# Issuing four bulk loads earlier in a hand-scheduled attention and feed-forward kernel: the three weight matrices and the last block of value rows

## The chip, the cores and the metric

The kernel runs on one core of a Trainium2 chip. The metric is the device time of one execution in microseconds (us), taken over several runs; lower is better.

## What is computed

The input x is 16 units of 64 rows by 256 columns, and ctx has the same shape. The reference does two blocks, each with a gated residual:

```python
x = x + tanh(g_xattn) * xattn(layernorm(x), ctx, ctx, gamma)   # 8 heads of 8 rows, softmax over 256 columns
x = x + tanh(g_ffn)   * ffn(layernorm(x))                      # per unit: 64 tokens of 256, inner width 1024
# ffn: 8-bit activations, ternary weights w_gate, w_up, w_down (1024 x 256 each)
#      h = silu(gate) * up; h = rms_norm(h) * ln_weight; down(h)
```

A ternary weight is round(w / mean|w|), cut to -1, 0, 1, so each matrix has to be loaded whole, summed in magnitude, rounded and cut before the first gate, up or down product can run.

## The kernel before, in words

The 1024 tokens are 8 tiles (t = 0 to 7) of 128 tokens; a tile is one group of 8 rows (one head) of all 16 units. For attention each tile has 16 items, one per unit, so there are 128 items in all (TOTAL), 16 per tile (PER).

The order of everything is written out by hand. Every engine (PE, ACT, DVE, POOL, and SP, which only issues DMAs) walks through the same list of steps, n = 0 to 239, and at each step does what tables of step numbers assign to it. There is no other scheduler. An engine executes its instructions strictly in this order and waits at semaphores, so a step number fixes the position of a piece of work on its engine relative to the rest, not its time.

Item n is scored for its maximum at step n (`score_for_max`, L1231: two matmuls, which need the "stack" of the item's tile), DVE takes the maxima (`reduce`, L966), POOL splits them in two parts (`split_maxima`, L570), PE transposes them (L1241), ACT casts them (`cast_maxima`, L750), and SP writes them with a small DMA into two rows of the stack of queries (`shift_rows`, L357 and L361, six steps after the end of a group of 8 items). At step n + 20 (LAG) item n is scored again with its maximum subtracted (`score`, L1251), ACT takes the exponential (`exp`, L741), and from step n + 26 groups of four items are multiplied with the values (`values`, L1265).

A stack is a pair of SBUF tiles, `qs` and `ks`, with three buffers (tile t uses buffer t % 3). It is built by a detour through DRAM: three bf16 parts of the queries and keys are computed, written to scratch (`k_to_dram` L309 and L310, `q_to_dram` L305, in runs of 512 B), and read back as 72 rows of 8 KB, once for qs (L319) and once for ks (L314), 576 KB each. SP issues the stack of tile 1 at step 2, and of tiles 2 to 7 at the steps 23, 41, 48, 67, 83 and 96 (STACK_AT); item 16t needs the stack of tile t. Parts of tiles 2 and 3 go out at step 4, of 4 and 5 at step 31, of 6 and 7 at step 42 (`parts_to_dram`).

Two kinds of bulk load stand beside this. SP issues `load_values` (L400) on its queue: the values vt of tile 0, of tile 1 and of tiles 2 to 7 (128, 128 and 768 KB) at the three steps of VALUES_AT. POOL copies them into padded buffers (`fill_values`, L541), first for tiles 0, 1 and 2 at the steps 9, 16 and 37 (FILL_AT). ACT issues `load_weight` (L733) on its own queue, at the end of the three steps of WEIGHT_AT: gate, up and down weights, 1024 KB each, into wf. At the steps 34, 46 and 49 (ABS_AT) ACT waits for the matrix and sums its magnitudes (`sum_weight`, L762). After step 52 the means exist, and at 54, 55 and 65 ACT rounds (L767), and at 52, 63 and 79 POOL cuts (L647, L649). The first gate and up products of the feed-forward part come at step 72.

The SP queue appears in the profile as q1, the ACT queue as q10. Both are served by the same 16 DMA engines.

SP's order around the change is: vt of tile 0 (step 1), x and ctx of tiles 4 and 5 and the stack of tile 1 (step 2), parts (step 4), vt of tile 1 (step 6), `shift_rows` and x and ctx of tiles 6 and 7 (step 10), `shift_rows` (14), `shift_rows` (22), stack of tile 2 (23), vt of tiles 2 to 7 (27), `shift_rows` (30), parts (31).

ACT's order: at step 0 two casts (L705) of the parts of tiles 2 and 3; from step 20 on one exponential per step, with casts between them.

Of the kernel before, what the change touches and what calls it, by code (L numbers as in the profile page):

```python
# [96 lines left out]
PARTS_AT = [4, 31, 42]  # L97
LOAD_AT = [0, 2, 10]
GATES_AT = 7
VALUES_AT = [1, 6, 27]  # L100
WEIGHT_AT = [22, 34, 40]
ABS_AT = [34, 46, 49]
ROUND_AT = [54, 55, 65]
CUT_AT = [52, 63, 79]
# [58 lines left out]
def build(nc, xh_d, kh_d, vt_d, gates_d, wg_d, wu_d, wd_d, lnw_d, scr_q, scr_k, scr_o, scr_i, out_d):  # L163
    ctx = ExitStack()
    with ctx:
# [132 lines left out]
        def _(sp):  # L298
# [27 lines left out]
            def next_stack(t):  # L326
                buf = t % STACKS
                wait_parts(t)
                if t >= STACKS:
                    sp.wait_ge(scored, PER * (t - STACKS + 1))  # L330
                    sp.dma_start(qs[KROWS:KROWS + 2, buf, :], qs[KROWS + 2:KROWS + 4, buf, :]).then_inc(stack_in[buf], DMA)
                else:
                    sp.wait_ge(k_ones, t + 1)
                    sp.wait_ge(q_zero, t + 1)
                load_queries(t)
                load_keys(t, 0, SPAN, stack_in[buf])
# [60 lines left out]
            def load_values(at):  # L397
                lo, hi = CHUNKS[at]
                each = KC * UNITS * DH
                sp.dma_start(vt[:, lo:hi, :, :, :].rearrange("p j c u d -> p (j c u d)"),  # L400
                             vt_d[:, lo * each:hi * each]).then_inc(vt_in[at], DMA)
# [22 lines left out]
            for n in range(STEPS):  # L424
# [7 lines left out]
                if n in STACK_AT:  # L432
                    next_stack(1 + STACK_AT.index(n))
                if n in VALUES_AT:
                    load_values(VALUES_AT.index(n))
                for r in range(2):
# [265 lines left out]
        def _(act):  # L702
# [29 lines left out]
            def load_weight(n):  # L732
                act.dma_start(wf[:, n, :], (wg_d, wu_d, wd_d)[n]).then_inc(w_in[n], DMA)  # L733
# [107 lines left out]
            for n in range(STEPS):  # L841
# [30 lines left out]
                if n == GATES_AT:  # L872
                    act.wait_ge(gate_in, DMA)
                    nc.scalar.activation(tg[:, :], gates[:, 0:2], ACT.Tanh).then_inc(tanhed, 1)
                if n in WEIGHT_AT:
                    load_weight(WEIGHT_AT.index(n))
                if n == NORM_W_AT:
# [535 lines left out]
```

## Time and profile before

| | us |
|---|---|
| median of 3 runs | 212.23 |
| lowest and highest run | 210.62 and 213.17 |
| the profiled execution | 210.62 |
| its span, first to last instruction | 208.7 |

The span is what the trace covers; the 1.9 us around it are start and end of the program. Times in the trace count from the start of the span. "PE" is the matmul engine, DVE, ACT and POOL the vector, scalar and general engines; "SPq" and "ACTq" rows are issues of DMAs on the queues of these engines. An entry "[5.67 <-DMA ks<-scr_k]" at the end of a row means that the engine stood idle for 5.67 us before it and that the end of that DMA released it.

### The profile page before, as it was taken

Reading aid. Unit: us, or ns where it says so; the run is one execution under the profiler, and the core shown is the slowest. Engines: PE = TensorE matmul, PEld = TensorE weight load, DVE = VectorE, ACT = ScalarE, POOL = GpSimd, SP = SyncE. Lnnn points to the kernel's source line nnn. Section 1 sums busy time; section 2 is a strip of 40 time slices with the busy share of each in tenths; the row PEclk is TensorE's granted clock in tenths of the full one; section 3 lists DMA queues with packets and bytes.
Section 4 is the critical chain, followed back from the end, with each engine's and each line's share of the span. In section 5 each row is a group of like instructions: output and inputs, shape, how many; then the busy total and the mean of one; then the engine's idle time right before and its main releaser. Section 6 shows DMA issues by size and latency. Waiting matters only on the chain. (4 is left out here: it accounts for less than half of the span.)

```text
span 208.7 us, 3851 instructions
## 1 busy us (share of the span) xinstructions
PE 143.3 (69%) x1260; PEld 81.7 (39%) x1260; DVE 150.0 (72%) x280; ACT 134.8 (65%) x261; POOL 133.7 (64%) x260
## 2 busy tenths in 40 slices
PE   0017287578719849879887998998977886645343
PEld 0014054354415525344453564654543434332221
DVE  7979879566606817759899987999927344689981
ACT  4431126869929955875788769879778985365420
POOL 5896949765310438877989786889886879821010
PEclk9999859999957976999999999999999999968555
DMA  5589886998993642571163257120120200000001
GB/s 135 174 249 280 223 231 152 270 371 262 291 274 107 185 124 86 158 195 32 33 181 100 60 121 191 35 77 27 34 79 26 62 25 0 27 0 0 0 30 50
DMA packets 20784, 25.86 MB, mean 124 GB/s; under 512 B 4482, under 2 KB 18050, under 8 KB 19362
## 3 DMA queue, kind: packets, MB, share of 16 engines
q1 hardware_dynamic: 20020, 21.36, 37.0%
q10 hardware_dynamic: 744, 4.26, 6.0%
q8 instruction: 10, 0.16, 0.3%
q14 instruction: 10, 0.08, 0.1%
HBM read 18.20 MB, written 7.19 MB: 122 GB/s over the span
## 5 line engine op out<-in xcount | busy, mean ns | idle before, releaser
L966 DVE TENSOR_REDUCE mx<-sr 128x2 f32<-128x512 f32 x128 | 81.3, 680 | 23.5 <-PE sr L1231 23.2
L741 ACT ACTIVATE pr<-sr 128x512 f32<-128x512 f32 x128 | 71.2, 603 | 11.0 <-PE sr L1251 10.3
L1231 PE MATMUL sr<-ks,qs 128*128 128x256 bf16 x256 | 51.4, 297 | 28.8 <-DMA qs<-scr_q 14.8
L1251 PE MATMUL sr<-qs,ks 128*128 128x256 bf16 x256 | 50.2, 284 | 8.3 <-DMA qs<-mp 4.0
L1231 PEld LDWEIGHTS sr<-ks,qs 128*128 128x128 bf16 x256 | 23.2, 105 | 48.4 <-issue 19.1
L1265 PE MATMUL ob<-pr,vw 128*32 128x256 f32 x512 | 35.5, 396 | 3.0 <-ACT pr L741 2.6
L1251 PEld LDWEIGHTS sr<-qs,ks 128*128 128x128 bf16 x256 | 23.2, 102 | 18.0 <-DMA qs<-mp 4.7
L1265 PEld LDWEIGHTS ob<-pr,vw 128*32 128x32 f32 x512 | 13.7, 112 | 16.5 <-ACT pr L741 6.9
L1305 PE MATMUL sr<-wt,xt 128*128 128x512 bf16 x64 | 16.8, 394 | 0.0
L1339 PE MATMUL sr<-wt,ht 128*128 128x256 bf16 x64 | 10.9, 324 | 7.7 <-ACT ht L823 3.7
L623 POOL TENSOR_TENSOR wf<-wf,lnw 128x1024 f32<-128x1024 f32 x6 | 14.1, 2355 | 1.7 <-DVE wf L1053 1.7
L791 ACT ACTIVATE kh<-sr,ghs 128x512 f32<-128x512 f32 x16 | 10.9, 685 | 5.7 <-PE sr L1305 5.5
L647 POOL TENSOR_SCALAR wf<-wf 128x2048 f32<-128x2048 f32 x3 | 5.7, 1892 | 12.9 <-ACT wf L767 12.7
L1043 DVE SCALAR_TENSOR_TENSOR kh<-kh,sr 128x512 f32<-128x512 f32 x16 | 10.8, 677 | 3.9 <-ACT kh L791 3.7
L541 POOL TENSOR_SCALAR vw<-vt,cx 128x128 f32<-128x128 f32 x16 | 9.6, 612 | 4.5 <-DMA vt<-in_vt 4.4
L750 ACT ACTIVATE mp<-sr 32x128 bf16<-32x128 bf16 (+1 forms) x18 | 4.6, 257 | 11.7 <-DMA qs<-mp 7.5
L1053 DVE TENSOR_TENSOR wf<-sr,kh 128x512 f32<-128x512 f32 x16 | 11.1, 691 | 0.6
L1339 PEld LDWEIGHTS sr<-wt,ht 128*128 128x128 bf16 x64 | 6.6, 111 | 11.2 <-issue 5.2
L816 ACT ACTIVATE yi<-wf 128x1024 bf16<-128x1024 f32 x6 | 6.4, 1063 | 5.4 <-POOL wf L636 5.4
L642 POOL TENSOR_TENSOR rh<-vh,mhalf 128x1 f32<-128x1 f32 x2 | 1.1, 560 | 13.5 <-DVE vh L1089 13.5
L757 ACT ACTIVATE osb<-ob 128x256 f32<-128x256 f32 x16 | 6.2, 389 | 5.4 <-PE ob L1265 5.2
L1124 DVE TENSOR_REDUCE ym<-wf 128x1 f32<-128x1024 f32 x6 | 7.2, 1206 | 2.6 <-POOL wf L623 2.6
(118 smaller groups left out, 234.7 us busy)
## 6 DMA issues: line engine op xcount, KB each, us to landing
qs<-scr_q SPq DMA_DIRECT2D x7, 576.0 KB
ks<-scr_k SPq DMA_DIRECT2D x7, 576.0 KB
scr_o<-osb SPq DMA_DIRECT2D x14, 128.0 KB, 4.1
scr_k<-kp SPq DMA_DIRECT2D x8, 192.0 KB, 7.2
scr_q<-qp SPq DMA_DIRECT2D x8, 192.0 KB, 6.8
scr_k<-kp SPq DMA_DIRECT2D x8, 128.0 KB, 7.5
wf<-in_wg ACTq DMA_DIRECT2D x1, 1024.0 KB, 11.9
wf<-in_wu ACTq DMA_DIRECT2D x1, 1024.0 KB, 6.5
```

The costliest lines, as they stand in the source:

```text
L541: nc.gpsimd.tensor_scalar(vw[:, t % VBUFS, a, :, :, 16 * a:16 * a + 8], src, cx[:, :], None, ALU.mult).then_inc(v_filled, 1)
L623: nc.gpsimd.tensor_tensor(y[:, t % 2, :], z[:, t % 2, :], lnw[:, :], ALU.mult).then_inc(y_done, 1)
L741: nc.scalar.activation(pr[:, b % PR_BUFS, m % 4, :], bank("score", m)[:, :], ACT.Exp, scale=float(DH) ** -0.5).then_inc(exp_done, 1)
L791: nc.scalar.activation(th[:, h, :], bank("gate", (t, h))[:, :], ACT.Tanh, scale=ghs[:, t:t + 1]).then_inc(tanh_done, 1)
L966: nc.vector.tensor_reduce(mx[:, h % 2, 2 * at:2 * at + 2], bank("max", n)[:, :].rearrange("p (c n) -> p c n", c=KC), axis=AX.X, op=ALU.max ...
L1043: nc.vector.scalar_tensor_tensor(out=th[:, h, :], in0=th[:, h, :], scalar=1.0, in1=gate[:, :], op0=ALU.add, op1=ALU.mult).then_inc(z_half, 1)
L1053: nc.vector.tensor_tensor(z[:, t % 2, half], up[:, :], th[:, h, :], ALU.mult).then_inc(z_done, 1)
L1231: mm = nc.tensor.matmul(bank("max", n)[:, c * COLS:(c + 1) * COLS], qs[:, t % STACKS, at:at + P], ks[:, t % STACKS, u * COLS:(u + 1) * COL ...
L1251: mm = nc.tensor.matmul(bank("score", m)[:, c * COLS:(c + 1) * COLS], ks[:, t % STACKS, at:at + P], qs[:, t % STACKS, u * COLS:(u + 1) * C ...
L1265: mm = nc.tensor.matmul(ob[32 * g:32 * g + 32, r, :], vw[:, t % VBUFS, a, c, 4 * r + g, :], pr[:, b % PR_BUFS, g, c * COLS:(c + 1) * COLS] ...
L1305: mm = nc.tensor.matmul(bank(kind, (t, h))[:, :], xt[:, c, :], w[:, c, h * 512:(h + 1) * 512], start=(c == 0), stop=(c == KC - 1))
L1339: mm = nc.tensor.matmul(bank("down", t)[:, 0:COLS], ht[:, c, :], wdt[:, c, :], start=(c == 0), stop=(c == IC - 1))
```

## The change

Two tables of step numbers change. The values of tiles 2 to 7 are issued at step 15 instead of 27, which puts them ahead of `shift_rows` at step 22 and of the stack of tile 2 at step 23 on SP's queue. The gate, up and down weights are issued at the steps 0, 20 and 26 instead of 22, 34 and 40. When they are consumed does not change.

```diff
-VALUES_AT = [1, 6, 27]
-WEIGHT_AT = [22, 34, 40]
+VALUES_AT = [1, 6, 15]
+WEIGHT_AT = [0, 20, 26]
 ABS_AT = [34, 46, 49]
```

## Rows read from the trace of the kernel before

**Rows 1.** The page: busy shares, then slices of 5.2 us in tenths (clock and DMA)

```profile
PE 143.3 (69%) x1260; PEld 81.7 (39%) x1260; DVE 150.0 (72%) x280; ACT 134.8 (65%) x261; POOL 133.7 (64%) x260
...
PEclk9999859999957976999999999999999999968555
DMA  5589886998993642571163257120120200000001
```

**Rows 2.** Waits: engine, line, waited for; us in total, times, longest us

```profile
DVE mx L966 <- PE sr L1231: 23.2, 23, 5.9
...
PE sr L1231 <- DMA ks<-scr_k: 12.9, 4, 5.7
...
POOL vw L541 <- DMA vt<-in_vt: 4.4, 2, 2.6
```

**Rows 3.** Timeline of PE: start us, us, instructions, [idle before <-releaser]

```profile
26.49 2.32 PE L1231 MATMUL sr<-ks,qs 128*128 128x256 bf16 x10 [4.47 <-DMA ks<-scr_k]
...
37.09 0.39 PE L1251 MATMUL sr<-qs,ks 128*128 128x256 bf16 x2
...
41.77 0.39 PE L1231 MATMUL sr<-ks,qs 128*128 128x256 bf16 x2 [1.87 <-DMA ks<-scr_k]
...
44.49 0.39 PE L1231 MATMUL sr<-ks,qs 128*128 128x256 bf16 x2
...
55.61 0.38 PE L1251 MATMUL sr<-qs,ks 128*128 128x256 bf16 x2
61.66 0.61 PE L1231 MATMUL sr<-ks,qs 128*128 128x256 bf16 x2 [5.67 <-DMA ks<-scr_k]
...
65.74 0.39 PE L1231 MATMUL sr<-ks,qs 128*128 128x256 bf16 x2
```

**Rows 4.** Timeline of SP's queue: start us, us of issuing, line

```profile
17.35 0.78 SPq L319 DMA_DIRECT2D qs<-scr_q  x1
...
30.01 1.21 SPq L357 DMA_DIRECT2D qs<-mp  x2
31.39 0.88 SPq L319 DMA_DIRECT2D qs<-scr_q  x1
...
33.17 0.51 SPq L400 DMA_DIRECT2D vt<-in_vt  x1
...
50.17 0.82 SPq L319 DMA_DIRECT2D qs<-scr_q  x1
...
85.82 0.81 SPq L319 DMA_DIRECT2D qs<-scr_q  x1
```

**Rows 5.** Timeline of ACT and its queue

```profile
13.99 0.63 ACT L705 ACTIVATE qp<-qf 128x512 bf16<-128x512 bf16 x1 [2.08 <-POOL qf L484]
...
29.91 0.60 ACT L741 ACTIVATE pr<-sr 128x512 f32<-128x512 f32 x1 [0.34 <-PE sr L1251]
...
36.08 1.09 ACT L741 ACTIVATE pr<-sr 128x512 f32<-128x512 f32 x2
...
45.54 1.91 ACT L762 ACTIVATE wt<-wf 128x2048 bf16<-128x2048 f32 x1 [1.22 <-DMA wf<-in_wg]
```

**Rows 6.** Windows: busy us of each engine (x), granted PE clock, DMA share, GB/s

```profile
17.35:26.50 9.15, 3.32 (x24) 1.69 (x22) 7.81 (x14) 1.05 (x3) 7.04 (x19) 0.88 0.91 248
...
31.50:33.50 2.00, 1.19 (x10) 0.72 (x9) 1.93 (x6) 0.53 (x1) 1.80 (x4) 1.00 0.34 65
...
42.00:50.00 8.00, 6.21 (x67) 3.75 (x65) 4.63 (x8) 5.90 (x12) 4.36 (x7) 1.00 1.03 363
...
52.00:61.70 9.70, 4.03 (x46) 2.26 (x39) 3.49 (x6) 6.34 (x12) 2.48 (x5) 0.83 0.91 278
...
90.00:92.00 2.00, 1.76 (x14) 1.30 (x15) 1.22 (x2) 1.95 (x6) 1.83 (x5) 1.00 0.76 197
...
94.00:96.00 2.00, 1.65 (x14) 0.82 (x11) 1.88 (x4) 0.81 (x2) 1.26 (x4) 1.00 0.03 7
```

**Rows 7.** DMA view of 36 to 50 us: queue, packets, MB, share of 16 engines

```profile
q10 hardware_dynamic: 288, 2.10, 40.0%
```

**Rows 8.** DMA issues, whole span: KB each, us from issue to landing

```profile
wf<-in_wg ACTq DMA_DIRECT2D x1, 1024.0 KB, 11.9
wf<-in_wu ACTq DMA_DIRECT2D x1, 1024.0 KB, 6.5
wf<-in_wd ACTq DMA_DIRECT2D x1, 1024.0 KB, 10.3
```

## The prediction

> **What bounds the kernel now.** I read the page first. No engine is above 72% [rows 1], so something makes them wait. The row of DMA tenths says where: 8, 9 and 9 in slices up to about 62 us, and rarely above 6 after 80 us. The view of waits names the victim: DVE's row of maxima waits 23.2 us for the matmuls of L1231, and these in turn wait for DMAs [rows 2]. The timeline of PE gives the places [rows 3]. Item 16 starts at 26.49 after 4.47 us of idling, item 32 at 41.77 after 1.87, item 48 at 61.66 after 5.67; each is released by the stack of its tile. I call the two later starts A (41.77) and B (61.66). These three holes are 12 of the 23.2 us. From 80 us on no load is late, DVE and ACT have plenty queued, and a shift of B simply moves the end by as much. So the change has to be judged by what it does to B.
>
> How B comes about: SP issues the fourth stack (tile 3) at step 41, at 50.17 [rows 4], that is 8.4 us after A, and it lands 11.5 us later, at 61.66. The work itself would have reached item 48 at about 56 (the last matmuls before the hole end at 55.99 [rows 3]). So B = A + 8.4 + 11.5 = A + 19.9, as long as the stack is the later of the two. The DMA side of these 11.5 us is shared: the down weights are issued at 50.94 and land 10.3 us later, at 61.2 [rows 8], so they travel beside the stack the whole way.
>
> **The change part by part.**
>
> Nothing is added or removed: the four DMAs have the same bytes, they only move in time. On ACT and SP an issue takes 0.4 to 0.5 us wherever it stands (the value load took 0.51 [rows 4]), so I cost the issuing itself at nothing.
>
> (a) Gate weights at step 0. On ACT they stand behind the two casts of step 0, so they go out at about 14.0 [rows 5] instead of 33.6. From then to the landing of the stack of tile 1 (26.5) the engines are 0.91 busy at 248 GB/s [rows 6]; there is no hole to hide in beyond that 0.09. What does 1 MB cost? Upper bound: 1.05 MB at 248 GB/s, 4.2 us. Lower bound: q10 moved 2.10 MB in 40.0% of 14 us, 5.6 us [rows 7], so 2.8 us for one matrix, less 9% of 12.5 us of free engine time (1.1), which leaves 1.7. I take 3.0, near the cost by engine time, since the packets of 8 KB were measured beside a crowded queue there too. Item 16 then starts at 29.5. Everything up to step 23 stands behind it, so the exponential of step 20 (29.91 [rows 5]) and the issue of the stack of tile 2 (31.39 [rows 4]) come 3 us later as well.
>
> (b) Values at step 15, up weights at step 20, down weights at step 26. Before, the engines had run dry when the stack of tile 2 was issued: 0.34 busy, 65 GB/s from 31.5 to 33.5 [rows 6]. The stack then shared only with the gate weights, and landed at 41.77. After, the values (0.79 MB) go out at about 33.0 ahead of it on the same queue, the up weights at about 33.0 on the other, and the down weights after step 26, at about 39 (36.1 [rows 5] plus 3). The old backlog is through at about 34.6. Values and up weights are 1.84 MB; at the 363 GB/s of 42 to 50 us, a stretch with the same mixture [rows 6], they need 5.1 us, to 39.7. Then stack and down weights travel together, 1.18 + 1.05 MB, which is just what the stretch 52.0 to 61.7 carried: 9.7 us, of which 1 to 1.5 us are a start that is hidden here because the queue never runs empty. I take 8.3 us. A comes out at 34.6 + 5.1 + 8.3 = 48.0, that is +6.2. Bounds: 2.23 MB at 363 GB/s and (a) at its lower bound give 44.8 (+3.0); the full 9.7 us and (a) at its upper bound give 50.6 (+8.8).
>
> The small DMA of `shift_rows` at step 22 now stands behind the values. Item 8 needs it at step 28, which PE reached at 37.09 [rows 3], so at 40.1 now; values land at about 39.7. If it is late by a microsecond, the hole at A swallows it. In the other direction POOL's wait for the values (part of 4.4 us [rows 2]) goes; POOL is off the path here, so this is worth nothing.
>
> (c) From A to B. ACT no longer waits 1.22 us for the gate weights at step 34 [rows 5]; that exponential and the cast of maxima that SP waits for come sooner, so step 41 is 7.2 us behind A instead of 8.4. Against this the clock: after the hole at B it was at its lower level, 1.2 GHz (a tenths digit of 5, then 7 [rows 1]), and three steps with one group of values took 65.74 - 61.66 = 4.08 us against 44.49 - 41.77 = 2.72 at 2.4 GHz after the short hole at A [rows 3]. That is 1.4 us, which now falls behind A, whose hole has about 5 us. So SP issues the stack of tile 3 at 48.0 + 7.2 + 1.4 = 56.6.
>
> Now it travels alone. The row for that is the stack of tile 5, issued at 85.82 [rows 4], which was through by 94.0 (197 GB/s at 90 to 92, and 7 GB/s from 94 on [rows 6]): 8.2 us instead of 11.5. B is 56.6 + 8.2 = 64.8. The work itself would be there at A + 14.2 - 1.2 + 1.4 = 62.4, so the hole at B shrinks from 5.7 to 2.4 us. At that length the clock did not fall at the old A (1.87 us), so the 1.4 us that followed the old B are saved: effective B 63.4, +1.7.
>
> The Trainium skill, DMA: Bandwidth & Descriptors, section on the semaphore increment of 16, says that a copy is split over the largest number of engines up to 16 that divides the slowest dimensions of both patterns; for the stack, 24 and 72, that is 12. The 0.76 busy of the lone stack agrees with 12 of 16. By this a lone stack cannot go faster however free the rest is, and a quarter of each weight matrix rides on engines that the stack does not use. Its section with rules for kernel authors advises to issue a DMA early, compute, and wait late; taken alone that makes the change a gain, and I carry this as a rival below.
>
> (d) After B. The steps up to 52 have their weights long before; the means, rounding and cutting are tied to steps, not to landings. The DMAs of sums and inverses stand behind the same stacks in the same order. I cost this at nothing; it would cost something only if the order on a queue changed, and after step 27 it does not.
>
> Sum: +1.7, rounded to +1.8 for a slightly later item 8. On the profiled execution that is 210.62 + 1.8 = 212.4; the profiled run is the lowest of three, and on the median it is 212.23 + 1.8 = 214.0. A measurement of this kernel can tell about 1% (2.1 us) from no change, so the likeliest case sits just inside "same". Its own range is -0.2 to +4.0.
>
> **The rivals.**
>
> R1, faster: the stretch behind A gives back more than A loses. A loses 6.2 only if the down weights take their full share ahead of the stack of tile 2. If they lag (the gate weights had to be finished after the stack last time: it landed at 41.77, they at 45.5 [rows 8], with issues at 31.4 and 33.6) and the dry stretch from 31.5 to 33.5 is filled with useful bytes, A is at about 44 (+2.2). Then B = 44 + 7.2 + 8.2 = 59.4, with no loss of clock at A, and the end moves by -2.3, with the saved clock at B by about -3: 209.5 on the median. It decides at A below 46.3. For it: the mechanism of "issue early, wait late", two real waits removed. Against it: 0.91 busy at the time of (a), so the bytes come before the stack and not in holes.
>
> R2, clearly slower: the stack of tile 3 isn't quicker without the down weights. The parts of tiles 4 and 5, 1 MB in runs of 512 B, are issued at step 31 behind the stack of tile 2 and only flow after A. I have them through 4.5 us after A, 4 us before the stack of tile 3 is issued. If the queues are still full then, that stack needs 11.5 us again, the clock is lost in both holes, and the end moves by 1.8 + 3.3 + 1.0 = +6.1, less a little for a hole that overlaps: 218 on the median. It decides from a backlog of more than 4 us at 56 us. For it: three loads pushed ahead of that queue. Against it: the total of bytes up to B has not grown.
>
> R3, nothing: B is set by the sum of bytes, and this is the same. All three matrices land before B in either version. Within 0.5 us of no change: 212.2.
>
> **How the numbers follow.** Forecast 0.43, R1 0.22, R2 0.20, R3 0.15. Of the forecast's case somewhat under half lies above +2.1, so slower by over 1% is 0.20 + 0.19 = 0.39; of R1 three quarters lie below -2.1, so faster by over 1% is 0.17; the rest, 0.44, is within 1%. The range goes from R1 (209.5) to R2 (218.0), with under 0.1 left out at either end.
>
> **What would show it right or wrong.** Right: PE's idle before item 16 grows by 3 us; item 32 starts near 48 with 5 us of idling, released by the stack; the wait of L762 is gone; item 48 starts between 62.5 and 65.5 with a hole under 3 us and the clock at its upper level behind it; the windows between 31 and 36 us show DMA above 0.85. Wrong: item 16 not moved (then (a) is free), item 32 before 46 (R1), or a hole of over 5 us before item 48 (R2). If the time from item 48 to the end differs by more than 1 us, step (d) is wrong.

## The result

The changed kernel takes 219.69 us (median of 4 runs, 219.08 to 220.95) against 212.7 us (4 runs, 210.62 to 213.26) for the kernel before. The ratio is 1.0354, with a 95% interval of 1.027 to 1.044: slower, by about 7 us. The forecast was 214.0 us (+1.8) with a range up to 218.0: the direction was right, the loss is about four times the forecast one, and the range was missed.

A second measurement of the same program (run h2) has a median of 219.65 against 213.42, with runs from 214.7 to 222.8. The ratios here and in the table compare only the fast executions of both kernels, in h2 three of ten (214.7 to 216.06), and give 1.011 there, while the medians of all executions give 1.033 in the first measurement and 1.029 in h2. So the change makes the kernel slower in both, but the size lies between 1.1 and 3.5%, depending on the measurement and on how one counts.

The execution profiled below took 220.53 us (span 218.7), one of the longer ones; the one profiled in h2 took 214.7 (span 212.9), the shortest of its ten. The page of after, against [rows 1]:

```profile
PE 147.9 (68%) x1252; PEld 84.0 (38%) x1260; DVE 150.5 (69%) x280; ACT 135.2 (62%) x261; POOL 134.0 (61%) x260
...
PEclk9999658596997698599999999999999998899555
DMA  5699878997168164257117216311111210000001
```

The engines have the same work as before; PE's busy time is 4.6 us longer with more time at the lower clock. The DMA row has changed its shape: the 9s, which reached to slice 12 before, are followed by a 1, a 6 and an 8 in the slices of 55 to 71 us. The DMA engines were empty for a while, and then busy again.

The timeline of PE, the rows that answer to [rows 3]:

```profile
30.42 2.32 PE L1231 MATMUL sr<-ks,qs 128*128 128x256 bf16 x10 [8.42 <-DMA ks<-scr_k]
...
39.71 0.61 PE L1251 MATMUL sr<-qs,ks 128*128 128x256 bf16 x2 [3.55 <-DMA qs<-mp]
...
51.94 0.61 PE L1231 MATMUL sr<-ks,qs 128*128 128x256 bf16 x2 [4.07 <-DMA ks<-scr_k]
...
70.04 0.61 PE L1231 MATMUL sr<-ks,qs 128*128 128x256 bf16 x2 [4.38 <-DMA ks<-scr_k]
```

Item 16 starts at 30.42 instead of 26.49, item 32 at 51.94 instead of 41.77, item 48 at 70.04 instead of 61.66. All three are still released by the stack of their tile. Between items 16 and 32 is a new hole of 3.55 us, released by qs<-mp: these are the rows of maxima that `shift_rows` writes, here for item 4, at step 24.

SP's queue and ACT's queue, against [rows 4, 5]:

```profile
21.05 3.33 SPq L310 DMA_DIRECT2D scr_k<-kp  x1
24.47 3.21 SPq L305 DMA_DIRECT2D scr_q<-qp  x2
27.72 2.71 SPq L400 DMA_DIRECT2D vt<-in_vt  x1
...
34.15 0.40 SPq L400 DMA_DIRECT2D vt<-in_vt  x1
...
35.97 1.39 SPq L319 DMA_DIRECT2D qs<-scr_q  x1
...
59.82 0.82 SPq L319 DMA_DIRECT2D qs<-scr_q  x1
```

```profile
14.39 0.39 ACTq L733 DMA_DIRECT2D wf<-in_wg  x1
...
33.65 0.34 ACTq L733 DMA_DIRECT2D wf<-in_wu  x1
...
42.07 0.33 ACTq L733 DMA_DIRECT2D wf<-in_wd  x1
```

The gate weights go out at 14.39, the up weights at 33.65, the values at 34.15, the stack of tile 2 at 35.97. The down weights go out at 42.07, 3 us later than I had them, because step 26 stood behind the hole. SP stood 9.3 us in three issues between 21.05 and 30.43, and was free again when item 16 started. In the trace of before it was held in the same place, for a shorter time, and also free again (26.29) when item 16 started (26.49):

```profile
23.02 3.27 SPq L400 DMA_DIRECT2D vt<-in_vt  x1
```

The up weights and values of after, KB and us from issue to landing:

```profile
wf<-in_wu ACTq DMA_DIRECT2D x1, 1024.0 KB, 10.5
vt<-in_vt SPq DMA_DIRECT2D x1, 768.0 KB, 10.3
```

Both bulk loads are down at about 44.4, then the stack needs until 51.9, 16.0 us after its issue (10.4 before). Windows of after (columns as in [rows 6]): the start of the early loads, the time until they are down, the time until the stack is down, both together, and the stretch in which the DMA engines have nothing to do:

```profile
31.00:36.00 5.00, 4.50 (x26) 2.72 (x23) 4.80 (x11) 1.95 (x4) 2.02 (x4) 0.67 0.72 200
34.60:44.40 9.80, 5.79 (x38) 2.84 (x36) 5.43 (x12) 4.27 (x8) 8.94 (x17) 0.66 0.91 283
44.40:51.90 7.50, 3.48 (x36) 1.96 (x33) 3.23 (x5) 4.31 (x9) 3.14 (x8) 0.96 0.97 264
34.60:51.90 17.30, 9.27 (x72) 4.80 (x69) 8.66 (x17) 8.58 (x17) 12.08 (x24) 0.79 0.94 275
56.00:60.00 4.00, 3.88 (x41) 2.36 (x39) 2.98 (x5) 3.58 (x9) 0.00 (x0) 1.00 0.01 2
```

The same program in its second trace (h2, span 212.9), timeline of PE:

```profile
30.18 2.32 PE L1231 MATMUL sr<-ks,qs 128*128 128x256 bf16 x10 [7.76 <-DMA ks<-scr_k]
...
38.29 0.41 PE L1251 MATMUL sr<-qs,ks 128*128 128x256 bf16 x2 [2.37 <-DMA qs<-mp]
...
50.29 0.61 PE L1231 MATMUL sr<-ks,qs 128*128 128x256 bf16 x2 [4.45 <-DMA ks<-scr_k]
...
67.55 0.39 PE L1231 MATMUL sr<-ks,qs 128*128 128x256 bf16 x2 [2.65 <-DMA ks<-scr_k]
```

Every landmark is there again, 0.2 to 2.5 us earlier, and the two matmuls of an item behind item 48 take 0.39 us instead of 0.61: the clock stayed at 2.4 GHz behind the hole of 2.65 us, and was at 1.2 GHz behind the one of 4.38 us. The up weights and the values, issued at 33.51 and 33.92, and the windows:

```profile
wf<-in_wu ACTq DMA_DIRECT2D x1, 1024.0 KB, 6.4
vt<-in_vt SPq DMA_DIRECT2D x1, 768.0 KB, 8.4
```

```profile
31.00:36.00 5.00, 4.79 (x25) 2.72 (x22) 4.90 (x11) 2.06 (x4) 2.16 (x5) 0.59 0.72 217
34.60:42.30 7.70, 5.33 (x37) 2.61 (x36) 5.19 (x11) 4.26 (x8) 6.89 (x14) 0.74 0.94 330
34.60:50.30 15.70, 8.88 (x73) 4.67 (x72) 8.37 (x16) 8.57 (x17) 12.29 (x24) 0.83 0.97 296
```

### The profile page after: what moved, and what is told of

The parts are those of the page before. It is cut to its first block and busy times, and to the rows that moved or that the text cites. A ratio compares the mean times of both kernels' runs of the same rounds, so it can differ in the third digit from the quotient of the medians.

```text
span 218.7 us, 3843 instructions
## 1 busy us (share of the span) xinstructions
PE 147.9 (68%) x1252; PEld 84.0 (38%) x1260; DVE 150.5 (69%) x280; ACT 135.2 (62%) x261; POOL 134.0 (61%) x260
## 5 line engine op out<-in xcount | busy, mean ns | idle before, releaser
L741 ACT ACTIVATE pr<-sr 128x512 f32<-128x512 f32 x128 | 71.6, 602 | 17.9 <-PE sr L1251 17.4
L1231 PE MATMUL sr<-ks,qs 128*128 128x256 bf16 x256 | 53.8, 310 | 33.5 <-DMA ks<-scr_k 17.2
L1251 PE MATMUL sr<-qs,ks 128*128 128x256 bf16 x256 | 51.9, 292 | 9.7 <-DMA qs<-mp 7.0
L1231 PEld LDWEIGHTS sr<-ks,qs 128*128 128x128 bf16 x256 | 24.2, 109 | 54.8 <-issue 20.3
L1265 PE MATMUL ob<-pr,vw 128*32 128x256 f32 x512 | 36.9, 409 | 2.6 <-ACT pr L741 2.6
L1251 PEld LDWEIGHTS sr<-qs,ks 128*128 128x128 bf16 x256 | 24.0, 104 | 19.6 <-DMA qs<-mp 7.9
L1265 PEld LDWEIGHTS ob<-pr,vw 128*32 128x32 f32 x512 | 13.9, 114 | 16.8 <-ACT pr L741 6.8
L1305 PE MATMUL sr<-wt,xt 128*128 128x512 bf16 x56 | 14.4, 379 | 1.2 <-DVE kh L1043 0.8
L623 POOL TENSOR_TENSOR wf<-wf,lnw 128x1024 f32<-128x1024 f32 x6 | 14.1, 2356 | 1.7 <-DVE wf L1053 1.7
L750 ACT ACTIVATE mp<-sr 32x128 bf16<-32x128 bf16 (+1 forms) x18 | 4.6, 256 | 14.2 <-PE sr L1241 14.1
L570 POOL COPY mxp<-mx 128x16 bf16<-128x16 bf16 (+1 forms) x18 | 3.5, 195 | 15.5 <-DVE mx L966 15.5
L1053 DVE TENSOR_TENSOR wf<-sr,kh 128x512 f32<-128x512 f32 x16 | 11.1, 691 | 0.6
L642 POOL TENSOR_TENSOR rh<-vh,mhalf 128x1 f32<-128x1 f32 x2 | 1.1, 560 | 13.5 <-DVE vh L1089 13.5
```

Source lines behind the costliest of these rows:

```text
L623: nc.gpsimd.tensor_tensor(y[:, t % 2, :], z[:, t % 2, :], lnw[:, :], ALU.mult).then_inc(y_done, 1)
L741: nc.scalar.activation(pr[:, b % PR_BUFS, m % 4, :], bank("score", m)[:, :], ACT.Exp, scale=float(DH) ** -0.5).then_inc(exp_done, 1)
L1053: nc.vector.tensor_tensor(z[:, t % 2, half], up[:, :], th[:, h, :], ALU.mult).then_inc(z_done, 1)
L1231: mm = nc.tensor.matmul(bank("max", n)[:, c * COLS:(c + 1) * COLS], qs[:, t % STACKS, at:at + P], ks[:, t % STACKS, u * COLS:(u + 1) * COL ...
L1251: mm = nc.tensor.matmul(bank("score", m)[:, c * COLS:(c + 1) * COLS], ks[:, t % STACKS, at:at + P], qs[:, t % STACKS, u * COLS:(u + 1) * C ...
L1265: mm = nc.tensor.matmul(ob[32 * g:32 * g + 32, r, :], vw[:, t % VBUFS, a, c, 4 * r + g, :], pr[:, b % PR_BUFS, g, c * COLS:(c + 1) * COLS] ...
```

## The experiments

The table has all runs. Items 16, 32 and 48 are the starts of their first matmul in the trace (L1231), and "stack 3" is the issue of the stack of tile 3. Ratios are against the kernel before, measured again with each group of runs. Times are us from the start of the span, one trace each.

| run | item 16 | item 32 | stack 3 | item 48 | median / before | ratio (95%) |
|---|---|---|---|---|---|---|
| before | 26.49 | 41.77 | 50.2 | 61.66 | | |
| h1 before, again | 27.06 | 44.32 | 51.7 | 63.62 | 214.72 / 213.42 | 1.001 (0.996 to 1.007) |
| after | 30.42 | 51.94 | 59.8 | 70.04 | 219.69 / 212.7 | 1.035 (1.027 to 1.044) |
| h2 after, again | 30.18 | 50.29 | 58.6 | 67.55 | 219.65 / 213.42 | 1.011 (1.005 to 1.017) |
| e1 values | 26.20 | 45.85 | 54.3 | 64.73 | 216.78 / 213.67 | 1.017 (1.009 to 1.026) |
| e2 gate | 31.80 | 46.51 | 53.6 | 65.45 | 215.68 / 213.67 | 1.013 (1.003 to 1.023) |
| e3 up, down | 27.47 | 46.67 | 53.8 | 63.02 | 214.7 / 213.67 | 0.997 (0.991 to 1.003) |
| e4 all weights | 29.50 | 50.65 | 59.0 | 68.23 | 216.04 / 213.67 | 1.012 (1.003 to 1.021) |
| f3 the same program | 30.19 | 47.97 | 55.8 | 65.55 | 215.83 / 212.89 | 1.016 (1.005 to 1.028) |
| f1 | 30.97 | 50.95 | 58.8 | 67.59 | 220.93 / 212.89 | 1.045 (1.035 to 1.055) |
| f2 | 31.46 | 50.81 | 59.2 | 68.66 | 216.23 / 212.89 | 1.022 (1.011 to 1.034) |
| f4 | 27.02 | 42.02 | 50.4 | 62.02 | 217.19 / 212.89 | 1.021 (1.006 to 1.035) |
| g4 half the gate | 29.82 | 45.45 | 52.7 | 64.68 | 214.07 / 213.29 | 1.001 (0.997 to 1.006) |
| g5 gate at step 13 | 27.71 | 44.91 | 52.0 | 64.84 | 214.92 / 213.29 | 1.011 (1.003 to 1.018) |
| g3 values split | 26.91 | 42.99 | 50.1 | 62.89 | 213.67 / 213.29 | 1.003 (0.999 to 1.006) |
| g1 gate after item 32 | 26.41 | 40.73 | 47.3 | 62.26 | 213.27 / 213.29 | 0.999 (0.994 to 1.003) |
| j1 | 30.82 | 54.18 | 61.6 | 70.64 | 220.07 / 213.42 | 1.029 (1.020 to 1.038) |
| k1 | 26.98 | 45.59 | 52.2 | 64.05 | 213.81 / 213.42 | 0.998 (0.993 to 1.003) |
| m1 | 31.27 | 53.59 | 57.7 | 71.92 | 222.66 / 214.29 | medians: 1.039 |
| m2 | 26.29 | 42.38 | 46.7 | 64.83 | 215.35 / 214.29 | 1.002 (0.996 to 1.007) |

**The two kernels as they are.** h1 and h2 have no edit.

> The kernel before, unchanged, as a null. Ratio 1.000 within its interval; a second trace of it: item 16 within 0.7 us of 26.5, item 32 within 1 us of 41.8, item 48 within 1.5 us of 61.7. If item 32 moves by 2 us or more, single traces don't carry differences of that size.

> The whole change, unchanged, a second time. Ratio 1.03 to 1.045; item 48 between 68 and 71, DMA idle before it 11 to 13 us.

The null has a ratio of 1.001, but item 32 lies 2.6 us later than in the first trace of the same program, and item 48 2.0 us later. The first trace of before, on which the prediction rests, was one of its quickest executions. The two traces of after differ by 1.7 and 2.5 us at these items. So from here a difference of item 32 below 2.5 us, seen in one trace, decides nothing; ratios and differences that recur in several traces do. The ratio forecast for the whole change in h2 (1.03 to 1.045) was missed: 1.011, and 1.029 by the medians; item 48 came at 67.55, just below its 68 to 71.

**Each part alone (e1 to e4).**

```diff
# e1
-VALUES_AT = [1, 6, 27]
+VALUES_AT = [1, 6, 15]
# e2
-WEIGHT_AT = [22, 34, 40]
+WEIGHT_AT = [0, 34, 40]
# e3
-WEIGHT_AT = [22, 34, 40]
+WEIGHT_AT = [22, 20, 26]
# e4
-WEIGHT_AT = [22, 34, 40]
+WEIGHT_AT = [0, 20, 26]
```

> Only the values of tiles 2 to 7 move (step 27 to 15); the weights stay at 22, 34, 40. Theory T1 (bytes ahead of a stack are paid in full at that stack): 0.79 MB more ahead of the stack of tile 2, so item 32 starts 2.2 to 3.5 us later than 41.8, some of it hidden in the dry stretch of 31.5 to 33.5 us; the end moves by +1 to +3. Theory T2 (the damage is done by bulk loads beside the small DMAs of shift_rows): the values stand ahead of shift_rows of step 22, so a hole of 1 to 3 us before item 8 is scored again (step 28), none at step 24; end +1 to +3 as well, but with the hole in front of step 28. Theory T3 (each load is harmless alone, only the sum hurts): within 0.5%.

> Only the gate weights move (step 22 to 0). T1: item 16 at 30.4 as with the whole change (+3.9), the stack of tile 2 issued near 35.3 and, with no weights beside it, landed 8 to 8.5 us later: item 32 near 43.5 (+1.8), item 48 at +1 to +2, end +1 to +2. T2: no hole at step 24 or 28, since no bulk load is in flight then; the same end. T3: within 0.5%.

> Only the up and down weights move (34, 40 to 20, 26); gate stays at 22, values at 27. T1: item 16 unchanged at 26.5; up and gate weights both beside the stack of tile 2, item 32 at 45 to 47 (+3 to +5), item 48 about +1 to +3. T2: a hole of about 3 us before item 4 is scored again (step 24), because its rows of maxima land behind the up weights of the other queue, and the issues of step 26 come later by as much; end +3 to +5. T3: within 0.5%.

> All three weights at 0, 20, 26, the values left at step 27. T1: the whole change less 0.79 MB ahead of the stack of tile 2, so item 32 about 3 us earlier than 51.9, near 49, and the end 2 to 3 us below that of the whole change (+4.5 to +5.5 against before). T2: the hole of 3.5 us at step 24 stays, and the end is within 1.5 us of the whole change. T3: below half of the whole change's loss.

The values alone cost 1.7%, the gate weights alone 1.3%, the up and down weights alone nothing that shows. Their sum, 2.8%, is just inside the interval of the whole in its first measurement (2.7 to 4.4%) and beside its 2.9% by medians in h2, but above the 1.1% that h2 has by its ratio. So the parts can add up, which isn't shown to better than a per cent. T3 is out for the values; for the gate weights the interval of e2 begins at 0.3%, and only e4, f3 and g5, which move them too and cost 1.1 to 1.6%, speak for a loss above 0.5%. T1 names the place rightly. In the trace of e2:

```profile
31.80 2.32 PE L1231 MATMUL sr<-ks,qs 128*128 128x256 bf16 x10 [9.02 <-DMA ks<-scr_k]
...
46.51 0.39 PE L1231 MATMUL sr<-ks,qs 128*128 128x256 bf16 x2 [1.00 <-DMA ks<-scr_k]
...
65.45 0.61 PE L1231 MATMUL sr<-ks,qs 128*128 128x256 bf16 x2 [6.04 <-DMA ks<-scr_k]
```

The gate weights delay item 16 to 31.8, and the stack of tile 2, which now has no weights beside it, takes 9.7 us (issued at 36.77, landed at 46.51) where it took 10.4. What was lost at item 16 isn't given back: +5.3 there, +4.7 at item 32, +3.8 at item 48. T1 had it recover to +1.8, since it took weights beside a stack to be dear. Here they cost about 1.2 us: the same stack with the gate weights issued after it takes 10.4, 9.8, 12.1 and 11.1 us in four traces (before, f4, h1, m2), and without them 9.7, 9.9 and 9.2 (e2, g5, g1). In e1 and e4 T1 is near (item 32 at 45.85, +4.1 where 2.2 to 3.5 was expected, and at 50.65 where 49 was), while the holes T2 wants at the steps 28 and 24 aren't there: none above 1.1 us in either trace.

T2 is right about the place in e3:

```profile
37.05 0.61 PE L1251 MATMUL sr<-qs,ks 128*128 128x256 bf16 x2 [3.85 <-DMA qs<-mp]
...
46.67 0.39 PE L1231 MATMUL sr<-ks,qs 128*128 128x256 bf16 x2 [1.68 <-DMA ks<-scr_k]
...
63.02 0.39 PE L1231 MATMUL sr<-ks,qs 128*128 128x256 bf16 x2 [2.04 <-DMA ks<-scr_k]
```

A hole of 3.85 us before step 24, released by the rows of maxima: SP had issued them at 29.89 to 31.2, and the up weights had gone out at 30.7 on the other queue. The rows, 2 KB each, needed about 6 us. In before, the same rows were issued by 30.0 and PE passed step 24 at 32.09 without waiting. Here the hole was mostly hidden, and the end didn't move. Item 32 is as late as T1 said (46.67), but item 48 isn't: from 32 to 48 e3 takes 16.4 us, where the two traces of before take 19.9 and 19.3, since the stack of tile 3, without the down weights beside it, lands 9.2 us after its issue instead of 11.5 and 11.9. So what the down weights give back between items 32 and 48 is real, and in e3 it pays for the delay at item 32.

**Ahead of the stack or behind it (f3, g3, g4, g5).**

```diff
# f3, on the whole change
-VALUES_AT = [1, 6, 15]
+VALUES_AT = [1, 6, 24]
# g3, on before: tile 2 at step 15, tiles 3 to 7 at 27 (and POOL waits for them at tile 3)
-CHUNKS = [(0, 1), (1, 2), (2, TILES)]
-VALUES_AT = [1, 6, 27]
+CHUNKS = [(0, 1), (1, 2), (2, 3), (3, TILES)]
+VALUES_AT = [1, 6, 15, 27]
# g4, on before: the gate matrix in two halves
-if n in WEIGHT_AT:
-    load_weight(WEIGHT_AT.index(n))
+if n in (0, 22):
+    load_weight(0, 0 if n == 0 else 1)
+elif n in WEIGHT_AT:
+    load_weight(WEIGHT_AT.index(n))
# g5, on before
-WEIGHT_AT = [22, 34, 40]
+WEIGHT_AT = [13, 34, 40]
```

> The whole change, but the values at step 24, right behind the stack of tile 2 on SP's queue instead of ahead of it; weights at 0, 20, 26. Theory J (what stands ahead of the stack is paid, what stands behind it isn't): like the run with the weights alone moved, +1% to +2% over before, 4 to 5 us below the whole change, though POOL has the values as early as before. Rival K (it is the total of early bytes that counts, whatever their order): within 1.5 us of the whole change.

> The kernel before, with the values of tile 2 alone (128 KB) at step 15 and those of tiles 3 to 7 (640 KB) at step 27. Theory J: 128 KB ahead of the stack of tile 2 cost a sixth of the 4 us that 768 KB cost, so item 32 within 1 us of 41.8, and the end within 0.7% of before; the bytes behind the stack are free. Rival L: item 32 near 45.8, as with all values there.

> The kernel before, with half of the gate weights (512 KB) issued at step 0 and the other half at step 22. Theory J (bytes issued ahead of a stack delay it in proportion): item 16 starts 2.0 us later than 26.5, half of the 4.0 of a whole matrix, and the end moves by +0.6%. Rival L (it is one more bulk transfer in flight that costs, not its bytes): item 16 at +3.5 to +4, as with the whole matrix.

> The kernel before, with the gate weights at step 13 of ACT, which comes near 21.0 us, 3.6 us after the stack of tile 1 was issued, instead of at 14.2 ahead of it. Theory J: the stack has most of its place already, item 16 starts 0 to 1.5 us late instead of 4; the maxima rows of item 0 then queue behind the weights, so a small hole (1 to 3 us) near step 20; end +0.3 to +1%. Rival K (any early megabyte costs its full transfer time): item 16 at +3 or later, end as with the gate at step 0, +1.3%.

f3 turned out to be e4 once more: SP has nothing to do between the steps 24 and 27, so both are the same program. That makes it a second measurement of "all weights early, values behind the stack": 1.012 and 1.016, against 1.035 for the same with the values ahead. By h2's 1.011 there would be no difference at all; by the medians of all executions it is 1.011 and 1.014 against 1.033 and 1.029. The order of two issues on one queue, the values before or after the stack of tile 2, is thus worth 1.5 to 2% by the medians, more than half of the loss, and one of the two ratios doesn't confirm it. The kernel before says the same from the other side: 128 KB ahead of the stack (g3) cost 0.3% or nothing, 768 KB (e1) cost 1.7%. J holds for the values.

For the gate weights J holds less well. Half of them delay item 16 by 3.3 us (4 was a whole matrix, 2.0 expected); a second trace of before had item 16 0.6 us later, so 2.8 to 3.3 against 3.4 to 3.9 is the fair pair. Its 29.82 even lies within the 29.5 to 31.8 of the nine traces with a whole matrix there, so at item 16 the rival L is nearer than J's proportion. The end moved by 0.1% only (0.6% expected). g5 has the gate weights 3.6 us behind the stack of tile 1:

```profile
27.71 2.32 PE L1231 MATMUL sr<-ks,qs 128*128 128x256 bf16 x10 [5.57 <-DMA ks<-scr_k]
...
32.62 0.61 PE L1251 MATMUL sr<-qs,ks 128*128 128x256 bf16 x2 [2.37 <-DMA qs<-mp]
...
44.91 0.39 PE L1231 MATMUL sr<-ks,qs 128*128 128x256 bf16 x2 [1.46 <-DMA ks<-scr_k]
...
64.84 0.61 PE L1231 MATMUL sr<-ks,qs 128*128 128x256 bf16 x2 [7.03 <-DMA ks<-scr_k]
```

Item 16 is only 1.2 us late, as J said. But the rows of maxima of the first items then leave a hole of 2.37 us before step 20, SP is held 6.3 us in two issues of parts behind the weights (1.8 in before, 3.7 in h1), and item 48 and the end are nearly as late as in e2 (+3.2 us, 1.1%), which is K's end with J's item 16. The gate weights put among the loads ahead of item 16 or of step 20 cost about 1% either way. This isn't so for every early megabyte, as e3 shows.

**Weights beside the stacks (g1).**

```diff
-WEIGHT_AT = [22, 34, 40]
-ABS_AT = [34, 46, 49]
+WEIGHT_AT = [32, 34, 40]
+ABS_AT = [43, 46, 49]
```

> The kernel before, with the gate weights at step 32 (after item 32 has started) and summed at step 43, so that no weights at all are beside the stack of tile 2. Forecast from the pair of runs (9.7 us without, 10.4 with weights issued 2.2 us after the stack): item 32 0.5 to 1 us earlier, then all three matrices fall between items 32 and 48 and the stack of tile 3 (11.5 us) gets slower by 0.5 to 2 us: end 0 to +1.5 us. If a weight matrix beside a stack costs its full 3 us, item 32 comes at 40.0, bounded by the work, and the end 1 to 2 us earlier.

Item 32 came 1.0 us earlier, and item 48 0.6 us later, with a ratio of 0.999. The stack of tile 3 needed 15.0 us beside and behind three matrices (11.5 before). For the gate weights later is as good as before, earlier isn't.

**The hole of step 24 and the parts behind the stack (f1, f2, f4).**

```diff
# f1 on the whole change, f4 on before
-PARTS_AT = [4, 31, 42]
+PARTS_AT = [4, 31, 55]
# f2, on the whole change
-WEIGHT_AT = [0, 20, 26]
+WEIGHT_AT = [0, 25, 26]
```

> The whole change, and the parts of tiles 6 and 7 go to DRAM at step 55 instead of 42, so nothing large stands behind the stack of tile 3 and no weights travel beside it. Theory F (what follows a stack on its own queue slows it): issue to landing falls from 10.2 us to the 8.2 of the stack of tile 5, item 48 starts about 2 us earlier (near 68.0), and with a hole under 3 us the clock stays up, another 1.4 us: end 2 to 3.4 us below the whole change. Rival G (a stack takes 9 to 10 us whatever follows it, the 8.2 being a luckier moment): item 48 within 0.7 us of 70.0, end within 1 us of the whole change.

> The whole change, but the up weights at step 25 instead of 20, so that no bulk load is beside the rows of maxima of items 4 to 7. Theory H (those small DMAs are held up by the up weights, and the hole costs time): the hole of 3.5 us before item 4 is scored again disappears; but if the stack of tile 2 decides item 32, this hole was hidden, item 32 stays at 50.5 to 52, and the end stays within 1.5 us of the whole change. Rival I (the hole is on the path, since it delays everything up to step 31): item 32 and the end come 2 to 3.5 us earlier.

> The kernel before, with the parts of tiles 6 and 7 at step 55 instead of 42. Theory F: the stack of tile 3 still has the down weights beside it but nothing large behind it: 11.5 us fall to about 10, item 48 near 60 (-1.5), end -1 to -2 us, unless the parts then hold up the sums and the rows of maxima of steps 54 to 59. Rival G: item 48 within 0.7 us of 61.7, end within 1%.

With nothing behind it and no weights, the stack of tile 3 took 8.8 us (58.83 to 67.59) in f1, against 10.2 and 9.0 in the two traces of after: between F and G, and within their spread. With the down weights beside it f4 took 11.65 us, 11.5 before: there F is wrong. The gain at the end failed in both, f4 lost 2%: at step 55 the parts stand in front of the loads of the sums, and DVE waits 8.2 us for these (den) after 60 us in f4 where it waits 6.0 and 6.5 in the traces of before. That is part of the loss; the rest isn't explained. f2 removes the hole, so the up weights at step 20 do cause it in this version, and item 32 is unchanged as H expects. Its end, 1.022, lies between the 1.035 and the 1.011 of the whole change, so whether the hole costs anything at the end stays undecided between H and I.

**Is it the idle time of the DMA engines? (j1, k1, m1, m2).** A ledger of the traces suggested it. From 10 us to item 48, first the two traces of before, then two of after:

```profile
10.00:61.70 51.70, 30.11 (x255) 17.77 (x256) 35.60 (x61) 27.53 (x54) 32.78 (x65) 0.90 0.88 259
```

```profile
10.00:63.60 53.60, 32.62 (x254) 19.36 (x254) 36.05 (x63) 27.78 (x54) 33.24 (x65) 0.86 0.86 249
```

```profile
10.00:70.00 60.00, 33.90 (x254) 19.45 (x254) 36.26 (x62) 27.63 (x54) 33.23 (x65) 0.82 0.79 228
```

```profile
10.00:67.60 57.60, 34.00 (x255) 19.30 (x256) 36.06 (x61) 27.93 (x54) 33.01 (x65) 0.82 0.80 234
```

GB/s times length gives 13.4, 13.3, 13.7 and 13.5 MB, share times length 45.5, 46.1, 47.4 and 46.1 us of engine time. The same bytes in the same engine time; what grows is the rest, 6.2 and 7.5 us of idle before, 12.6 and 11.5 after. The other versions have 5.8 to 13.9. This says where the time is, not yet what a cure would be.

```diff
# j1 on the whole change, k1 on before: ACT's sum of the gate weights later
-ABS_AT = [34, 46, 49]
+ABS_AT = [42, 46, 49]
# k1 also: stack of tile 2 earlier
-STACK_AT = [2, 23, 41, 48, 67, 83, 96]
+STACK_AT = [2, 15, 41, 48, 67, 83, 96]
# m1 on the whole change, m2 on before: stack of tile 3 earlier
-STACK_AT = [2, 23, 41, 48, 67, 83, 96]
+STACK_AT = [2, 23, 37, 48, 67, 83, 96]
```

> The whole change, with the sum of magnitudes of the gate weights at step 42 instead of 34, so that 2.1 us of ACT no longer stand ahead of the cast of maxima (step 36) and the issue of the stack of tile 3 (step 41). Nothing about the bulk loads changes. Theory M (item 48 = 10 + DMA time + DMA idle; the engines stand idle here only because step 41 comes late): the stack of tile 3 goes out 2 us earlier, idle falls by 2, item 48 comes 2 us earlier and so does the end: about 1% below the whole change. Rival N (ACT or the clock sets item 48, the idle is a by-product): item 48 and the end within 0.7 us of the whole change.

> The kernel before, with the same move of the sum to step 42, and the stack of tile 2 issued at step 15 instead of 23, right after the maxima rows of item 4, where the DMA engines were running dry. Theory M: the two idle stretches (31.5 to 33.5 and 50 to 52.5) shrink by 1.4 and 1.2 us, item 48 comes 1.5 to 2.6 us earlier, end -0.7 to -1.2%. Rival O (maxima rows of step 22 now wait behind the stack, as they did behind the values): a hole before step 28 that eats it, end within 0.5%.

> The whole change, and the stack of tile 3 issued at step 37 instead of 41, ahead of the maxima rows of items 24 to 31. Theory M (what is lost is DMA idle before item 48): the stack goes out about 3.5 us earlier, at item 32 + 4.5 us, the idle between items 32 and 48 falls from about 8 to 5 us, item 48 comes 1.5 to 3 us earlier (the rows behind the stack cost a small hole at step 44), its own hole is short, the clock stays up, and the end comes 2 to 4 us below the whole change: ratio to before 1.01 to 1.02. Rival N (the idle is a by-product): item 48 within 1 us of 67.5 to 70.0, and the ratio not below that of the whole change.

> The kernel before with the same move of the stack of tile 3. Theory M: little idle to take (1.4 to 2 us), and the maxima rows of step 38 now wait behind the stack, so item 48 moves by -1 to +1 us and the end stays within 0.7%. Rival N: a hole of 3 us or more at step 44 and no gain elsewhere, end +1%. If the end comes more than 1% below before, this is the version to keep.

None of the four gained anything. j1 shows why a single trace of this kernel is hard to read, timeline of PE:

```profile
48.00 0.61 PE L1251 MATMUL sr<-qs,ks 128*128 128x256 bf16 x2 [6.42 <-DMA qs<-mp]
...
54.18 0.39 PE L1231 MATMUL sr<-ks,qs 128*128 128x256 bf16 x2 [1.87 <-DMA ks<-scr_k]
...
70.64 0.39 PE L1231 MATMUL sr<-ks,qs 128*128 128x256 bf16 x2 [1.46 <-DMA ks<-scr_k]
```

Here the rows of maxima of item 8 (step 28, behind the values on SP's queue) came 6.42 us late, and the hole in front of item 32 is only 1.87 us. It is still the stack that releases item 32, at 54.2, 2 to 4 us later than in the traces of after, so most of the time lost to the late rows is hidden behind the stack. j1 and m1 have no hole at step 24, and so the down weights (39.0 and 39.6, against 42.1 and 40.5 in after and h2) and the first parts (43.2 and 43.7, against 46.9 and 44.8) went out sooner beside the stack, which took 17.9 and 16.8 us (16.0 and 14.5). That one comes from the other is likely, but no run shows it. m1 took the idle ahead of the stack of tile 3 away as planned (the stack went out at 57.74, 4.2 us behind item 32) and lost all of it again:

```profile
47.31 0.61 PE L1251 MATMUL sr<-qs,ks 128*128 128x256 bf16 x2 [5.20 <-DMA qs<-mp]
...
53.59 0.39 PE L1231 MATMUL sr<-ks,qs 128*128 128x256 bf16 x2 [1.14 <-DMA ks<-scr_k]
...
66.98 0.61 PE L1251 MATMUL sr<-qs,ks 128*128 128x256 bf16 x2 [3.23 <-DMA qs<-mp]
```

The stack was down by 67, 3 us earlier than in the first trace of after, but the rows of maxima of item 24 stood behind it and landed with it. PE waited for them at step 44 instead of for the stack at step 48, the clock went down there, and item 48 came at 71.9. m2 is the same in the kernel before: a hole of 6.59 us at step 44 and item 48 1.2 to 3.2 us later, though its ratio is 1.002. k1 has 2.85 us at step 28. So M is right as a ledger, but in these four runs wrong as a lever: as long as the small DMAs share a queue with the stacks, filling the idle time moves the wait from the stack to the rows. No version here beats the kernel before; e3, g1, g3, g4, k1 and m2 can't be told from it.

## Why the prediction was wrong

The step that failed is the sum up to item 32, and in it the term for the bytes in front of the stack of tile 2: values and up weights were given 5.1 us and took 9.8 and 7.7 us. Smaller misses with the same sign stand before and behind it.

- **What bounds the kernel**: right in the main. The late starts of items 16, 32 and 48 are released by stacks in all four traces of the two kernels; only k1 (item 32), m1 and m2 (item 48) are limited otherwise. That "a shift of B simply moves the end by as much" holds over many traces and not for one: from item 48 to the end it takes 147.0 and 149.9 us before, 148.7 and 145.4 after, and between 145.4 and 151.3 in all twenty traces, without getting longer or shorter as item 48 comes later.
- **Issuing at no cost**: not so. The 0.4 to 0.5 us "wherever it stands" overlooked a row of the same trace, SP's 3.27 us for the 128 KB of tile 1. With the gate weights ahead SP stood 9.3 us in three issues.
- **(a), gate weights at step 0**: a delay of 3.0 us forecast for item 16. Measured 3.9 in the first trace; over the nine traces with the whole matrix at step 0 item 16 starts between 29.5 and 31.8 (mean 30.7), over the nine with no bulk load moved ahead of it between 26.2 and 27.5 (mean 26.8). That lies inside my bounds of 1.7 and 4.2. It was carried on in full and more: the stack of tile 2 went out 4.6 and 4.4 us later, not 3.0. SP came free 4.1 us later, and issuing the values took another 0.4.
- **(b), item 32**: 48.0 forecast, 51.94 and 50.29 measured. Mis-sized were the values and up weights: 5.1 us by the rate of 363 GB/s. The 363 came from a stretch in which no stack was moving, so it didn't have the same mixture. The real stretches ran at 283 and 330 GB/s, and they carried 2.8 and 2.5 MB where the term has 1.84: what was left of x and ctx and, by the bytes on SP's queue, 0.5 to 0.7 MB of the stack itself went with them. Stack and down weights then took 7.5 and 8.0 us (8.3 forecast), which looks right only because part of the stack was already through. From 34.6 us to item 32 the engines moved 4.75 and 4.64 MB, and the sum has 4.07. By the measured rates (275 and 296 GB/s) the missing 0.6 to 0.7 MB are 2 to 2.5 us, an estimate; some of it is the parts of tiles 4 and 5, which were taken to flow only after item 32 and were issued at 46.9 and 44.8.
- **The sign for (b)**: DMA above 0.85 from 31 to 36 us was to show it right. It was 0.72 in both traces: the early loads were still at the issuing engines when the DMA engines had room.
- **The small rows**: the step I treated only for step 22. I had the DMA of `shift_rows` at step 22 behind the values, "swallowed" by the hole at item 32, and overlooked that of step 14 beside the up weights on the other queue. It was the one that came late: 3.55 and 2.37 us at step 24 in after, 3.85 in e3. Where the rows of step 22 were late instead (j1, m1), the stack still came last at item 32, so "swallowed" holds there, though the hole was 5.2 to 6.4 us long and not one microsecond.
- **(c), from item 32 to item 48**: 16.8 us forecast, 18.1 and 17.3 measured. The leg to the issue of the stack was right (8.6 forecast, 7.9 and 8.3 measured). The lone stack took 10.2 and 9.0 us, not the 8.2 of tile 5. The saved clock came true only in h2 of the two traces: holes of up to 3.1 us at item 48 (h2, f2, e3, e4, f1, j1) left it up, those of 3.8 us and more but one (e1, 4.03) brought it down. From item 48 to 64 it is 17.4 us in h2, 21.6 in after, and 20.1 and 20.3 in the two traces of before, so the clock and what hangs on it are worth up to 4 us, not 1.4.
- **(d), after item 48**: costed at nothing, with "more than 1 us" of difference as the sign of being wrong. Against the first trace of before it is +1.6 in after and -1.7 in h2, of which -1.4 were forecast for the clock. Two traces of before differ by 2.8 us here, so this sign couldn't decide.
- **The sum**: item 48 was forecast at +3.1, the end at +1.7. In the first trace the stack of tile 2 was issued 1.6 us later than forecast (36.0 against 34.4), took 2.4 more to land, the way to item 48 took 1.3 more, and from there to the end 3.0 more, of which 1.4 are the clock that wasn't saved: 8.3 more, +10.0 for this execution. In h2 the same four are 1.4, 0.9, 0.5 and -0.3: +4.2. The medians, +7 us, lie between. What is common to both is that everything up to item 32 was taken as quicker than it is when many things are in flight. Three slips in the working are small beside this: the lower bound for item 32 is 44.5 by its own terms and not 44.8; the stretch 52.0 to 61.7 carried 2.69 MB and not 2.23 (which at its rate would need 8.0 us, near the 8.3 taken); R1's -2.3 and -1.4 make -3.7 and not -3, so the range should have begun at 208.5.
- **The rivals**: R1 (0.22) and R3 (0.15) are wrong, the loss is real. R2 comes nearest in size (218 us) by a wrong mechanism: the stack of tile 3 did get quicker, the queues were empty, not full, when it was issued (0.01 busy from 56 to 60 us), and the hole of over 5 us at item 48 that was its sign didn't come (4.38 and 2.65).
- **Early issue**: it cost 1.3% for the gate weights and 1.7% for the values, at a time when the engines were 0.9 busy with loads that were due sooner. The Trainium skill's rule to issue a DMA early and wait late (DMA: Bandwidth & Descriptors, Rules for kernel authors) speaks of the fixed setup cost that overlaps; the cost here is another one, that of the bytes. A lone stack took 8.2 to 10.2 us, and 8.8 us for tile 3 with nothing behind it, where 11.5 was the time beside the down weights; the engines were 0.76 busy with the lone stack of before. By the Trainium skill (same page, Why a DMA increments its semaphore by 16 and not by 1) a copy runs on the largest number of engines up to 16 that divides both slowest dimensions, 12 for a stack, and the 0.76 agrees with it.

What stays open: how the DMA engines share their time between a 2 KB transfer and an 8 KB-row load in another queue (two traces of after have holes of 3.6 and 2.4 us at step 24, two of the version with the values behind the stack, e4 and f3, none above 1.1 us), why item 32 differs by up to 2.7 us between two traces of one program, why executions of the changed kernel spread from 214.7 to 222.8 us, and what sets the time behind item 48. Giving the rows of maxima a queue without bulk loads wasn't tried.

## What to carry to other kernels

A load is not free because its consumer is far away: ask which transfer is due next, and whether the new one is issued before it; here moving the values from behind such a transfer to ahead of it cost 1.7% alone, and moving them back took 1.5 to 2% off by the medians. List every small DMA that shares the engines with a bulk load, not only those on its queue, and the instruction that waits for each. And take two traces of the kernel before where its waits are for DMAs; one of them may be its best day.

## What the runs showed of the hardware that I had not expected

- A transfer of 2 KB in flight with a 1 MB load of 8 KB rows took 4.4 to 5.9 us to be seen by its consumer in three traces, also with the load on the other queue (e3: rows issued by 31.2, PE released at 37.05; after: issued by 34.1, released at 39.71; h2: 33.9 and 38.29). In e4 and f3, with the same weights in flight, it didn't hold PE up.
- With a weight matrix issued about 2 us behind it on the other queue, the stack of tile 2 took 9.8 to 12.1 us (four traces), without one 9.2 to 9.9 (three). In e3, with the up weights issued 1.9 us ahead of the stack and the gate and down weights behind, it took 14.1 us.
- Issuing itself can block: SP stood 6.3 us in two issues of parts in g5, where it stood 1.8 and 3.7 us in the two traces of before, and up to 3.3 us in one issue in after and before.
